# k-nearest-neighbour message passing: a third tile of batch 1 transposed by DMA

## The edit

Tile 2 of batch 1 goes the first way: it joins `DMA_TILES`, GpSimd gets `add_self(1, 2)` ahead of `wt_tails(1)`, ScalarE gets `turned_copy(1, 2)` ahead of the one `mix_copy` that remains, and SyncE issues a seventh transpose. PE loses one `mix_tile`; the one for tile 3 stands between the tails and the heads of batch 0's second half. The wait for GpSimd's rows stands behind the tails, and one PSUM bank is enough for `mixt_ps`.

```diff
-    DMA_TILES = [list(range(NT)), [0, 1]]
+    DMA_TILES = [list(range(NT)), [0, 1, 2]]
...
-        mixt_ps = bank[6:8]
+        mixt_ps = bank[6:7]
...
             add_self(1, 1)
+            add_self(1, 2)
             wt_tails(1)
...
             turned_copy(1, 1)
+            turned_copy(1, 2)
             for i, r in enumerate(PE_TILES[1]):
                 mix_copy(i, r)
...
             mixed(0, 0, slice(0, N), u_ps[0][0])
+            mixed_tails(0, 1, slice(0, N), u_ps[0][1])
             pe.wait_ge(row_copied[1], 2)
-            mix_tile(0, 2)
-            mixed_tails(0, 1, slice(0, N), u_ps[0][1])
-            mix_tile(1, 3)
+            mix_tile(0, 3)
             mixed_heads(0, 1, slice(0, N), u_ps[0][1])
             pe.wait_ge(mix_copied, 2 * NT)
             u_product(1, FIRST)
```

## The computation

```python
idx = _knn_indices(xyz, K)                 # K = 8, top_k of -(|a|^2 + |b|^2 - 2 a.b)
idx_t = jnp.transpose(idx, (0, 2, 1))[:, None, :, :]
for i in range(NUM_BLOCKS):                # 4
    shortcut = points                      # (2, 256, 512)
    p = _lrelu(points)                     # slope 0.01
    g = _group_point(p, idx_t)
    c = jnp.einsum('oi,bin->bon', w_center[i], p)
    gn = jnp.einsum('oi,bikn->bokn', w_neighbor[i], g)
    points = (c + gn.sum(axis=2)) / (K + 1.0) + shortcut
```

## Baseline

| what | value |
|---|---|
| median of 3 runs (lowest to highest) | 82.01 us (81.65 to 82.3) |
| time of the profiled execution | 80.91 us |
| span of its trace | 79.1 us |
| PE busy | 75.4 us (95%) |
| DVE (VectorE) busy | 59.9 us (76%) |
| ACT (ScalarE) busy | 41.0 us (52%) |
| POOL (GpSimd) busy | 17.8 us (23%) |
| granted TensorE clock, mean | 1.0 of full speed |

### Profiler output for the unedited kernel

One profiled execution on the slowest core, in us unless ns is written; L12 is line 12 of the kernel. 1 busy time (PEld: TensorE's weight loads), 2 busy tenths in 40 slices (PEclk: granted clock), 3 DMA queues, 4 the chain that ended last, 5 costly groups with the idle time before them and its releaser, 6 DMA issues.

```text
span 79.1 us, 1195 instructions
## 1 busy us (share of the span) xinstructions
PE 75.4 (95%) x457; PEld 65.6 (83%) x457; DVE 59.9 (76%) x99; ACT 41.0 (52%) x73; POOL 17.8 (23%) x29
## 2 busy tenths in 40 slices
PE   3999999999999999999999999999999999999980
PEld 1389969998899977688999888999888899988870
DVE  1079997999699999399994799995679999274440
ACT  6399949999769595922265033372533226320000
POOL 6200001999999991000000000000000000000000
PEclk9999999999999999999999999999999999999999
DMA  0999990002303333000000000000000000003333
GB/s 25 306 364 376 381 380 25 8 0 55 78 2 64 66 70 66 0 0 8 4 0 0 0 0 0 0 0 0 8 0 0 0 0 0 0 0 128 137 133 133
DMA packets 6213, 5.57 MB, mean 70 GB/s; under 512 B 3520, under 2 KB 4288, under 8 KB 6208
## 3 DMA queue, kind: packets, MB, share of 16 engines
q1 hardware_dynamic: 6208, 5.51, 21.8%
HBM read 3.67 MB, written 1.05 MB: 60 GB/s over the span
## 4 chain that ended last, share of the span: by engine, by line
PE 74%; POOL 12%; ACT 3%; issue 3%; DMA 3%; DVE 1%; POOLq 0%
PE bank L456 22%; PE bank L482 19%; PE bank L487 19%; PE bank L418 8%; POOL act_tail L188 5%; PE bank L502 4%; POOL squares L162 4%; DMA left_t<-left 3%; POOL left L177 2%; ACT squares L217 1%; PE bank L439 1%; POOL wt_tail L181 1%; ACT gram L222 1%; ACT mix L237 1%; PE bank L447 1%
## 5 line engine op out<-in xcount | busy, mean ns | idle before, releaser
L482 PE MATMUL bank<-mix,t_tail 128*128 128x512 f32 (+2 forms) x68 | 17.8, 384 | 0.2 <-ACT mix L237 0.2
L487 PE MATMUL bank<-mix,t_head 128*128 128x512 f32 (+2 forms) x68 | 17.6, 381 | 0.0
L456 PE MATMUL bank<-wt_tail,act_head 128*128 128x256 f32 x64 | 16.5, 285 | 0.0
L456 PE MATMUL bank<-wt_head,act_head 128*128 128x256 f32 x64 | 16.4, 283 | 0.0
L270 ACT ACTIVATE act_head<-feat 128x512 fp32r<-128x512 f32 x12 | 7.6, 632 | 16.8 <-DVE feat L368 16.8
L487 PEld LDWEIGHTS bank<-mix,t_head 128*128 128x128 f32 x68 | 12.4, 188 | 2.3
L482 PEld LDWEIGHTS bank<-mix,t_tail 128*128 128x128 f32 x68 | 12.2, 188 | 2.6 <-issue 0.3
L361 DVE TENSOR_TENSOR t_tail<-bank,t_head 128x512 fp32r<-128x512 f32 x16 | 10.7, 687 | 4.2 <-ACT t_head L263 4.1
L456 PEld LDWEIGHTS bank<-wt_tail,act_head 128*128 128x128 f32 x64 | 12.2, 191 | 0.2
L456 PEld LDWEIGHTS bank<-wt_head,act_head 128*128 128x128 f32 x64 | 12.2, 191 | 0.1
L263 ACT ACTIVATE t_head<-bank 128x512 fp32r<-128x512 f32 x16 | 9.3, 594 | 5.4 <-PE bank L456 4.7
(11 more groups left out here) (46 smaller groups left out, 84.9 us busy)
## 6 DMA issues: line engine op xcount, KB each, us to landing
xyz<-ctx_dram SPq DMA_DIRECT2D x8, 256.0 KB, 3.6
feat<-x_dram SPq DMA_DIRECT2D x2, 512.0 KB, 6.9
out_dram<-feat SPq DMA_DIRECT2D x3, 256.0 KB, 2.0
wt<-wt_dram SPq DMA_DIRECT2D x1, 512.0 KB, 5.7
out_dram<-feat SPq DMA_DIRECT2D x1, 192.0 KB, 1.9
left_t<-left SPq DMA_TRANSPOSE x6, 2.4
out_dram<-feat SPq DMA_DIRECT2D x1, 64.0 KB, 1.6
```

The costliest lines, as they stand in the source:

```text
L456: mm = pe.matmul(t_ps[b][m % H][:, j * D:(j + 1) * D], left_part[:, b, t, m * P:(m + 1) * P], right_part[:, layer, t, :], start=(start and ...
L482: pe.matmul(ps[:, cols], t_tail[:, b, m, t * P:(t + 1) * P], mix[:, b, m, cols], start=(m == 0), stop=False)
L487: mm = pe.matmul(ps[:, cols], t_head[:, b, m, t * P:(t + 1) * P], mix[:, b, m, cols], start=False, stop=(m == NT - 1))
```

## A guess before measuring

The prediction took PE to bound this stretch, with batch 1's mixing product delayed by a late tile copy. It summed 82.01 + 0.55 = 82.55 us and predicted 82.5 us, range 81.8 to 83.1 us.

## Measured

Change in run time: +0.76%.

With the change the kernel took 82.48 us (median of 22 runs, 81.37 to 82.9), and the kernel before, run beside it, 81.39 us (22 runs, 80.92 to 82.3). The ratio is 1.0076 with a 95% interval of 1.0042 to 1.0110: slower by about 0.6 us. The two medians lie further apart, 1.09 us, and the means of all 22 runs 0.82 us: the ratio goes by the fast runs of each kernel alone, and 9 of the changed kernel's 22 and 3 of the other's lie over 1.5% above the fastest and are left out. The 82.01 us of the table before came from three runs and lies 0.6 us above the median of 22.

What follows compares the result with a forecast made beforehand.

Steps and rivals of the forecast that it cites:

- PE bounds the stretch and starts the product when it is free: Batch 1's mixing products: waits run through PE's matmuls nearly without a break; they begin at 33.3 us, right after the heads.
- PE gives up five small matmuls, 0.3 to 0.4 us: On PE, the change removes five small matmuls: 0.30 us, perhaps 0.4 us with the switch between kinds of matmul.
- The queue holds the third transpose: On SyncE's queue, tile 1's transpose, taken at 28.7 us, holds it 1.19 us; the third is issued at 29.9 us.
- The landing, 2.4 us: Batch 1's third transpose lands 2.4 us after its issue, at 32.3 us.
- From the copy to the product, 0.5 to 0.6 us: PE, free 0.3 to 0.4 us earlier, waits about 0.7 us; batch 1's product starts 0.5 to 0.6 us later.
- ScalarE's order: ScalarE's SBUF copy ends at 33.0 us; the last tile's copy, placed behind it, at 33.7 us, against 33.07 before.
- Activation heads slip equally, so nothing makes it good: Batch 0's first activation heads queue behind the same copies and slip equally; later blocks, which PE fills, recover nothing.
- The rival, a transpose that overlaps the second one more: Third transpose lands about 0.9 us sooner, PE's wait vanishes, its 0.3 us remain: 81.7 us; no separate chance given.
- The absolute number: Whole kernel's time after the change: 82.01 us before plus 0.55 us, predicted as 82.5 us.

## Review

### Why the prediction was right

The forecast was a kernel slower by 0.55 us, at 82.5 us. It is slower by 0.67 us in the trace's stretch from the first mixing product to the last update, and by 0.6 us (0.76%) in the ratio of times. The mechanism was the forecast one, a tile that arrives late; its sum has weak places, told below.

**The main cause, stated outright.** Batch 1's third mixing tile arrives too late, because its DMA transpose stands behind the second tile's on SyncE's queue, and ScalarE's last copy stands behind the third tile's. That last copy ends 0.67 us later than before, counted from the first mixing product (5.04 us against 4.37), and PE waits 0.82 us before batch 1's mixing product. When the third tile's copy was given data that was there already, the loss was gone (48.01 us from first mixing product to last update, against 48.76 us changed and 48.09 us before; ratio of times 0.9974). When the second tile's transpose was left out, so that the queue was free, it was gone as well (47.82 us, 0.9973).

**PE bounds the stretch and starts the product when it is free: not quite.** The weight load of batch 1's product already waited 0.23 us for ScalarE's last copy before the change, and started 0.05 us behind it (33.07 and 33.12 us). In eight traces of seven kernels the stretch moved with the end of that copy one for one, within 0.01 us, but for the one in which a later weight product was shorter too. So the copy was what set the start, before as well as after.

**PE gives up five small matmuls, 0.3 to 0.4 us: right, and worth nothing here.** PE was free 0.36 us earlier. With the third tile's data on hand early, the stretch was only 0.08 us shorter than before, the 0.07 us that the last copy was earlier, and the weight load waited 0.55 us for it. With the queue free for the third transpose it was 0.27 us shorter, again as much as the copy was earlier. Work taken from PE shows only as far as what PE waits for at the next product is ready sooner.

**The queue holds the third transpose: right in time, and the addition isn't the cause.** The prediction had the third transpose issued 1.2 us after the second, at 29.9 us in the clock of the trace before. It was issued at 31.28 us in a trace that runs 1.36 us later, which is 29.92 us. Of this, 0.81 us was pure waiting on the queue after GpSimd was done. Without GpSimd's addition to this tile nothing moved (48.75 us); without the second transpose the third was issued 0.03 us after its addition.

**The landing, 2.4 us: slightly short.** It was 2.50 us for this transpose. With it the third copy starts at 33.80 us, 0.14 us later than forecast in the same clock, but the two copies took 1.30 us together, not 1.4, and the last ends at 35.10 us against a forecast 35.06.

**From the copy to the product, 0.5 to 0.6 us: the step that doesn't follow from its own figures.** The forecast had the last copy end at 33.7 us in place of 33.07, which is 0.63 us, and PE, free at 33.3 us less 0.3 to 0.4, wait 0.7 us, which gives 33.6 to 33.7 us and so only 0.3 to 0.4 us of delay. The 0.55 us of the sum lies between the two. What the runs show is that the copy's lateness passes on whole: the last copy ends 0.67 us later and the weight load starts 0.67 us later (35.15 - 1.36 = 33.79 us against 33.12). The size of the sum was right partly by luck; the term as it should have stood was 0.63 us.

**ScalarE's order: right, and the larger half.** The copy of the PE tile, ready early, was placed behind the late one. With the two changed round the last copy ended 2.22 us after the second transposed copy began, in place of 2.62 us, and the stretch fell by 0.43 us, to 48.33 us; the ratio is 1.0044, still slower.

**Activation heads slip equally, so nothing makes it good: half right.** The loss does stay to the end. But it isn't carried by the heads: with batch 0's first head made ahead of the third copy, VectorE's 1.9 us wait was gone and PE's wait was as long (0.84 us). The next weight product was then shorter (5.75 us in place of 5.89), but it had been 5.93 us in the kernel before too.

**The rival, a transpose that overlaps the second one more:** didn't happen. The two copies begin 1.32 us apart (32.48 and 33.80 us), close to the queue's 1.2 to 1.3 us per transpose.

**The absolute number was helped by chance.** The forecast added 0.55 us to 82.01 us, the median of three runs; over 22 runs the kernel before takes 81.39 us. The medians of 22 lie 1.09 us apart, twice the forecast. What supports the forecast is the ratio (0.6 us) and the traces (0.67 us); the rest of the 1.09 us was not traced to a cause.

### What to carry to other kernels

Before work is moved from a full engine to an idle path, follow the last piece through that path: when its input is ready, how long the queue is held by the piece ahead, how long to the landing, and what stands behind it in the consumer's order. Here PE gave up 0.3 us and waited 0.8 us, though the DMA engines, GpSimd and ScalarE all had idle time by their busy shares. Look also at the waits of the weight loads: a chain that runs through PE without a break can still be paced by a copy, as the 0.23 us here showed. If something must come late on an in-order engine, let it be the last in the order: putting the copy that was ready in front recovered 0.43 us of 0.67.

### What the runs showed of the hardware that was not expected

A transpose of 128x512 bf16 within SBUF that finds SyncE's queue free holds it for 1.19 us and lands 2.4 us after its issue. The second of two issued back to back held it for 1.27 us and landed after 2.5 us, so the two copies that wait for them began 1.32 us apart.

The opening varied more than the whole effect: the 36 gram matmuls behind the warm-up took 5.76 us in the one trace of the kernel before and from 6.16 to 7.10 us in the seven traces of the others (7.10 and 6.70 us in the two of the changed kernel), at a granted clock of 1.0 in both kernels. What sets it wasn't looked into beyond the landing of the loads; a single pair of traces would have shown 2.0 us for a change that costs 0.67.
